# A hybrid block on eight cores: the front's order of work, a semaphore for the triangle, and the masks' sums in bf16

**Profile.** One profiled execution on the slowest core, in us unless ns is written; L12 is line 12 of the kernel. 1 busy time (PEld: TensorE's weight loads), 2 busy tenths in 40 slices (PEclk: granted clock), 3 DMA queues, 4 the chain that ended last, 5 costly groups with the idle time before them and its releaser, 6 DMA issues.

```text
span 117.0 us, 3847 instructions; the slowest of 8 cores (114.3 to 117.0 us)
## 1 busy us (share of the span) xinstructions
PE 100.0 (85%) x1198; PEld 66.7 (57%) x1204; DVE 72.2 (62%) x207; ACT 72.2 (62%) x188; POOL 44.4 (38%) x108
## 2 busy tenths in 40 slices
PE   3999966789898699898798879999979999969881
PEld 0646715266775486476466537666547566848531
DVE  4376779996727336953584586798866999021321
ACT  1232297787964534446259756947588989898130
POOL 7700040059752463444533686226230450324200
PEclk9999999999999977999999999999999999999999
DMA  1826998810000000215233124311520000000000
GB/s 38 187 58 206 224 152 168 125 43 0 0 6 3 6 0 3 60 49 158 63 95 126 34 45 108 108 30 39 143 70 0 6 22 6 6 0 6 0 22 22
DMA packets 6815, 7.13 MB, mean 61 GB/s; under 512 B 3851, under 2 KB 5259, under 8 KB 6796
## 3 DMA queue, kind: packets, MB, share of 16 engines
q1 hardware_dynamic: 6506, 6.64, 24.1%
q10 hardware_dynamic: 290, 0.24, 1.0%
HBM read 4.53 MB, written 1.05 MB: 48 GB/s over the span
## 4 chain that ended last, share of the span: by engine, by line
PE 58%; issue 12%; DVE 9%; ACT 6%; DMA 5%; SPq 5%; POOL 2%; DVEq 1%; ACTq 0%; POOLq 0%
PE ps L1181 9%; PE ps L1164 8%; PE ps L1133 7%; PE ps L1129 5%; PE ps L880 4%; DMA qs<-scratch 4%; ACT probs_ring L836 2%; SPq L516 2%; PE ps L1092 2%; PE ps L962 2%; DMA vrow<-vectors 2%; SPq L511 2%; PE ps L1094 2%; POOL rstd L582 1%; PE ps L1209 1%
## 5 line engine op out<-in xcount | busy, mean ns | idle before, releaser
L1532 DVE TENSOR_REDUCE mrow<-ps 128x1 f32<-128x384 f32 (+3 forms) x44 | 26.1, 636 | 6.6 <-PE ps L1133 6.5
L836 ACT ACTIVATE probs_ring<-ps 128x512 f32<-128x512 f32 (+1 forms) x44 | 22.7, 560 | 2.8 <-PE ps L1164 2.6
L1164 PE MATMUL ps<-qs,ks 128*128 128x128 bf16 x160 | 15.0, 219 | 1.9 <-ACT probs_ring L836 1.6
L663 POOL TENSOR_SCALAR_AFFINE_SELECT probs_ring<-probs_ring 128x512 f32<-128x512 f32 x16 | 10.2, 644 | 15.1 <-ACT probs_ring L836 15.0
L1133 PE MATMUL ps<-ks,qs 128*128 128x128 bf16 (+3 forms) x64 | 15.4, 298 | 0.0
L1164 PEld LDWEIGHTS ps<-qs,ks 128*128 128x128 bf16 x160 | 10.7, 97 | 5.9 <-issue 5.1
L1129 PE MATMUL ps<-cbf 128*128 128x128 bf16 (+2 forms) x44 | 10.7, 243 | 2.2 <-DMA qs<-scratch 1.1
L1181 PE MATMUL ps<-probs_ring,va 128*32 128x128 f32 x320 | 11.3, 276 | 0.1
L880 PE MATMUL ps<-heat 128*128 128x512 bf16 x23 | 8.9, 509 | 1.6 <-POOL heat L533 1.5
L824 ACT ACTIVATE qs<-ps 32x512 bf16<-32x512 f32 x16 | 9.0, 585 | 1.8 <-PE ps L1143 1.6
L1181 PEld LDWEIGHTS ps<-probs_ring,va 128*32 128x32 f32 x320 | 8.1, 109 | 1.9 <-issue 1.3
(11 more groups left out here) (210 smaller groups left out, 209.1 us busy)
## 6 DMA issues: line engine op xcount, KB each, us to landing
ks<-scratch SPq DMA_DIRECT2D x12, 96.0 KB
qs<-scratch SPq DMA_DIRECT2D x4, 288.0 KB
qs<-zeros SPq DMA_DIRECT2D x1, 896.0 KB
scratch<-parts SPq DMA_DIRECT2D x24, 32.0 KB, 1.5
cs<-rope SPq DMA_DIRECT2D x2, 256.0 KB
ks<-head_rows SPq DMA_DIRECT2D x1, 512.0 KB
w<-weights SPq DMA_DIRECT2D x1, 384.0 KB, 4.0
ks<-zeros SPq DMA_DIRECT2D x1, 384.0 KB
```

The lines of the kernel that those rows point to most:

```text
L663: pool.affine_select(diagonal, diagonal, [[0, 4], [1, P]], ALU.is_ge, 0.0, base=0, channel_multiplier=-1).then_inc(causal_ready, 1)
L836: act.activation(probs(c, n * m, m), ps[:, score_bank(c, n), 0:m * (c + 1) * P].rearrange("p (m n) -> p m n", m=m), ACT.Exp, scale=SCALE). ...
L1164: mm = pe.matmul(o[:, i, kt, :], ks[:, kt, h, :], qs[:, c, h, :], start=(i == 0 and kt == 0), stop=True, skip_group_check=True)
L1532: dve.tensor_reduce(mrow[:, c, h:h + m], ps[:, bank, 0:m * width].rearrange("p (m k) -> p m k", m=m), AX.X, ALU.max).then_inc(max_done, 1)
```

**Timings so far.**

| what | value |
|---|---|
| median of three runs | 118.72 us (117.41 to 119.46) |
| profiled execution: its time, its span | 118.64 us, 117.0 us |
| span of the eight cores | 114.3 to 117.0 us |
| TensorE busy | 100.0 us (85%) |
| VectorE, ScalarE busy | 72.2 us (62%) each |
| GpSimd busy | 44.4 us (38%) |

**Computes.**

```python
x = x + deltanet(layernorm(x))        # gated linear attention with decays, then out-projection and a layernorm
x = x + layernorm(x) @ sign(W).T
x = x + causal_attention(layernorm(x))  # 16 heads of 8, rope, softmax, projection
x = x + layernorm(x) @ sign(W).T

# inside deltanet, per token t and head (j: two decay rates)
beta_eff = minimum(sigmoid(beta_t) * r, 0.9999)
S = S * beta_eff + g_t * outer(k_t, v_t);  z = z * beta_eff + g_t * k_t
y_t = sum_j softmax(mix_t)_j * (q_t @ S_j) / (q_t . z_j + 1e-6)
```

**Modification.** In VectorE's set-up, hsum becomes bf16 and is reduced with max, and corner is read from the bf16 identity. The triangle copy gets a semaphore of its own, tri_ready, which the triangle product waits for instead of scan_set. ScalarE waits for the constants only ahead of the first by_head. GpSimd's two norm pieces change places (xnb first, then xb), and VectorE's waits for them follow. TensorE projects queries and keys ahead of values. All four order strings are new.

```diff
 PE_ORDER = (
-    "hhbhhhhhhhfhhhfkkhkuhhhhfhhhkhhhkfddfuddyskuyysdysmdmyykmdhmsyosomymoyodmskwoswoyowyywxxzxwxtzwaatwzaxxz"
-    "xxaxxvtzxxzaavvvtazeaxxvxaxeaxexvexaxeaxxvtxxvxaxeaxaxaaatxeavxxaxeaxaxaeaxaxaxeaxxaxtvxaxaaxaxavaaatvva"
-    "eaaaeaeaaaevvveeeeee"
+    "hhhbhhhhhfhhfhkhkhhhfuhhhhkkkfddfuddyskyuyysdmsdmhykymshhmhdhoysomdmoyymoskwsowoywyyowxxzxxwztwaatwvzxxa"
+    "zaxxvvxvxtxzexaaztaavexaxexxvxaxaexxeaxxvtxxvxaxeaxaxazaxeataevxaxaxaxeaxaxexaxaxavtxaxxaaaxxaxavaaatvva"
+    "eaaaeaaeaaevvveeeeee"
 )
 ACT_ORDER = (
-    "nvsskskkskkkkspssupsyskbkymsmsmmmyommooossomowowoywwoowwzwxxzaxwxzzwazwzaazxxaaexxaaeaaeeaaxeaxaaaaxxeaa"
-    "aaaaeaeaaaaxzxaaaaaaaxeaxaaaeaaaaaeeeee"
+    "nvssksskkkkkksussppssykbkmymsmmsmosmymoosomoowowoywwoowzwwxxzaawxxwzzaazezxxzaaaxxeaaeaeaaxxeawaaaaexxaa"
+    "aaaeeaazaaaxaxaaaaaaaxexaaaaeaaaaaeeeee"
 )
 DVE_ORDER = (
-    "ncncccccgcgcgcgkgcgkgggggkuuqqgsusqqysysysmymyqqymssosommymoyymssqqwsoowyywyxxxxzwwzxxzxxxxxxzzzexxexxzx"
-    "exxxexxxxxxexxexxxexxxxxxexxxxxxxeeeeeeeee"
+    "ncnccccccgggcgggkggkcgugcugkqqssguqqyyysssmmqysyymqsosommymyosymsqsqwoowyyywxxxxzwwzxxzxxxxxexezzzxxzxxe"
+    "xxxxexxxxxxexxeexxxxxxxxexxxxxxxxeeeeeeeee"
 )
 POOL_ORDER = (
-    "bnpbbpbsnuussmvmmsmosoososwowowtttzwtwzwazttzaaattaaaettattaaeattattaaaae"
+    "nvbbpbsbuupsnsmmmmsosoosowsowowttzwttawawzaazttzttaaeattattaeattaattaaaae"
 )
...
-        hsum = sb("hsum", [P, HJ])
+        hsum = sb("hsum", [P, HJ], BF16)
...
+        tri_ready = sem("tri_ready")
...
             def norm(_):
                 yield
+                pool.wait_ge(xn_scan, C)
+                pool.wait_ge(wout_ready, 1)
+                pool.tensor_tensor(xnb[:, :, :], xn[:, :, :], row_vector(vec, VEC_BOUT), ALU.add).then_inc(xb_ready, 1)
+                yield
                 pool.wait_ge(x_in, 16)
                 pool.wait_ge(vec_ready, 1)
                 pool.tensor_tensor(xb[:, :, :], x0[:, :, :], row_vector(vec, VEC_LNB), ALU.add).then_inc(xb_ready, 1)
-                yield
-                pool.wait_ge(xn_scan, C)
-                pool.wait_ge(wout_ready, 1)
-                pool.tensor_tensor(xnb[:, :, :], xn[:, :, :], row_vector(vec, VEC_BOUT), ALU.add).then_inc(xb_ready, 1)
...
             act.preload_act_table_set("natural_log_exp_and_others")
-            act.wait_ge(consts_in, 16)
...
                 for n in range(2):
                     yield
+                    act.wait_ge(consts_in, 16)
                     by_head(act, 0, n)
...
                 pe.wait_ge(alog_ready, 1)
-                pe.wait_ge(scan_set, 1)
+                pe.wait_ge(tri_ready, 1)
...
                 pe.wait_ge(xnt_scan, 1)
                 pe.wait_ge(front_in, 16)
+                pe.matmul(ps[:, BK_Y[1], :], w[:, W_Q:W_Q + D], xnT[:, :], start=True, stop=True).then_inc(qk_ps, 1)
+                yield
+                pe.matmul(ps[:, BK_G, :], w[:, W_K:W_K + D], xnT[:, :], start=True, stop=True).then_inc(qk_ps, 1)
+                yield
                 project(xnT, w[:, W_V:W_V + D], BK_E[0]).then_inc(val_ps, 1)
-                yield
-                pe.matmul(ps[:, BK_Y[1], :], w[:, W_Q:W_Q + D], xnT[:, :], start=True, stop=True).then_inc(qk_ps, 1)
-                yield
-                pe.matmul(ps[:, BK_G, :], w[:, W_K:W_K + D], xnT[:, :], start=True, stop=True).then_inc(qk_ps, 1)
...
                 dve.tensor_reduce(hsum[:, :], ident[:, 0:PARTS * QUAD].rearrange("p (k j) -> p j k", j=HJ),
-                                  AX.X, ALU.add).then_inc(set_dve, 1)
+                                  AX.X, ALU.max).then_inc(set_dve, 1)
...
                 for q in range(NQ):
                     rows = slice(LB * q, LB * q + LB)
-                    dve.tensor_copy(tri_l[rows, :], tri[rows, rows])
+                    ins = dve.tensor_copy(tri_l[rows, :], tri[rows, rows])
+                ins.then_inc(tri_ready, 1)
...
-                corner = ident[last, last]
+                corner = ident_bf[last, last]
...
                 dve.wait_ge(product_ps[c], OUT_PRODUCT)
-                dve.wait_ge(xb_ready, 2)
+                dve.wait_ge(xb_ready, 1)
                 dve.tensor_tensor(hres[:, c, :], quarter(bank, 1), xnb[:, c, :], ALU.add).then_inc(made[c], 1)
                 yield
                 dve.wait_ge(rstd_ready[c], roots(1))
                 dve.wait_ge(hg_ready[c], 1)
+                dve.wait_ge(xb_ready, 2)
```

More of the change, by code:

```diff
@@ L1024, in features @@
                 pe.wait_ge(front_in, 16)
-                project(xnT, w[:, W_V:W_V + D], BK_E[0]).then_inc(val_ps, 1)
-                yield
                 pe.matmul(ps[:, BK_Y[1], :], w[:, W_Q:W_Q + D], xnT[:, :], start=True, stop=True).then_inc(qk_ps, 1)
@@ L1029, in features @@
                 pe.matmul(ps[:, BK_G, :], w[:, W_K:W_K + D], xnT[:, :], start=True, stop=True).then_inc(qk_ps, 1)
+                yield
+                project(xnT, w[:, W_V:W_V + D], BK_E[0]).then_inc(val_ps, 1)
                 yield
```

**After the run.** Run time went up by 1.8%.

| | before | after |
|---|---|---|
| median of four runs | 118.64 us | 120.40 us (120.12 to 120.49) |
| after against before | | 1.0176, 95% interval 1.0121 to 1.0231 |
| profiled execution, slowest span | 118.64 us, 117.0 us | 120.40 us, 118.5 us |
| first hres of tile 0, eight cores | 32.3 to 33.9 us | 30.9 to 31.5 us on six, 32.8 and 32.9 us on two |

The kernel is slower by 1.8%, although its front is faster.

A forecast was written before the change was run, and what follows sets the result against it. VectorE's written order was taken to pace the first 25 us, and TensorE to be busy almost without a break from about 57 us. 0.4 + 0.6 + 0.9 = 1.9 us, 1.7 carried: 117.0 us, range 114.9 to 119.0.

The forecast's parts named there:

- one heating product fewer: TensorE's front: one heating product fewer stands ahead of the transposes, estimated to gain about 0.4 us.
- an ownh operation moved: VectorE's front: one ownh operation of 0.74 us goes from behind the gates into the wait ahead of them, gaining 0.6 us.
- alogm freed of GpSimd's xb: Front, log decays: without GpSimd's xb addition beside it, alogm falls from 1.53 to about 0.6 us, gaining 0.9 us.
- the first am: First masked product inside a block: should start near 23 us instead of 24.83.
- so an earlier front should simply shift the rest: From about 57 us on TensorE is busy almost without a break, so the front's gain should carry through.
- the carrying of 1.7 us to the end: Whole kernel: of the 1.9 us off the profile's path, 1.7 us should reach the end, giving 117.0 us.
- The strongest way to the other side: sgn and neighbours hold back lown and vg, GpSimd hands the first qp over late, the state chain loses 1 us: 119.8 us.
- xnb's collision with vg: Sums for later residuals against gated values: their collision takes back about the 0.6 us that sgn should shrink by.

**Why the prediction was wrong.**

The prediction was 117.0 us with a range up to 119.0; measured were 120.4 us.

**The main cause of the slower time is TensorE's granted clock.** The new order of TensorE's work behind the front leaves it sparse stretches at 50 to 54 and 60 to 63 us, after which the clock fell to 0.50, 1.2 GHz instead of 2.4, on six of eight cores in the profile, on four of them twice and on one for twice as long. The kernel before has such falls too, but fewer: 38 of 552 cores had a mean clock of 0.975 or less in 69 runs, against 20 of 32 after the change. With before's order put back behind the front, no core fell in the profile and the ratio went from 1.0176 to 1.0030. With nothing but five products of zeros in TensorE's waits near 50 us no core fell in the profile either, and it went to 1.0013: more work, and 1.6% less time.

**The front's own gain was there at the first hres, but one of its terms was one core's.** Expected were 1.9 us from one heating product fewer, an ownh operation moved and alogm freed of GpSimd's xb. On the slowest core alogm went from 1.53 to 0.52 us (expected 0.6), and the first am from 24.83 to 23.34 (expected near 23). At the first hres, tile 0's residual sum behind the recurrence, the six cores whose TensorE had its full clock by 10.5 us are at 30.9 to 31.5 us, against 32.3 to 33.9 us for all eight before. That is 1.4 us at the low ends and 2.4 us at the high ends of these ranges. But the 0.9 us for alogm, read from core 4, stood on two of eight cores. Before the change, on core 3 and then on core 6:

```profile
14.28 1.27 POOL L554 TENSOR_TENSOR xb<-x,vec 128x512 f32<-128x512 f32 x1
14.53 1.09 DVE L1411 TENSOR_TENSOR bneg<-bneg,bln 128x64 f32<-128x64 f32 x1 [0.79 <-ACT bln L721]
16.15 0.51 DVE L1416 TENSOR_SCALAR alogm<-bneg 64x192 f32<-64x192 f32 x2
```

```profile
14.51 0.22 DVE L1411 TENSOR_TENSOR bneg<-bneg,bln 128x64 f32<-128x64 f32 x1 [0.80 <-ACT bln L721]
15.28 0.51 DVE L1416 TENSOR_SCALAR alogm<-bneg 64x192 f32<-64x192 f32 x2
16.44 1.28 POOL L554 TENSOR_TENSOR xb<-x,vec 128x512 f32<-128x512 f32 x1
```

xb ran beside alogm on cores 1 and 4 (1.57 and 1.53 us), beside the addition ahead of it on cores 0, 3 and 7 (0.94 to 1.33 us instead of 0.22), and beside neither on cores 2, 5 and 6, where this term had nothing to give. The slow operation follows xb from core to core, so the cause is shown, though no run moved xb alone. The Trainium skill, "SBUF — State Buffer", section "Who interferes with whom", says that some VectorE operations and GpSimd's hold a shared port against each other. These rows agree with it.

**A cost left out: TensorE's new first letters.** The prediction counted one heating product fewer ahead of the transposes as 0.4 us gained and nothing against it. In the kernels with the new first letters, 10 of 40 cores (five profiles) reached the full clock only at 13.8 to 15.1 us, all others by 10.5 us. In the changed kernel's profile the gates' and the queries' products then took 1.90 and 1.91 us instead of 1.06 and 1.02, 1.7 us together. With the first 18 letters of before none of 16 cores rose late (two profiles), nor did any of 8 before the change. The runs without a profile agree: of the cores with a mean clock of 0.995 or more, 74 of 218 spanned 115.8 us or longer in three kernels with the new first letters, and 3 of 113 in the two with before's. Which of those letters matters was not separated; two heating products more elsewhere in the front did not end it. In the three profiles without falls the late cores spanned 116.0 to 117.3 us and the others 114.0 to 114.9. As the slowest of eight cores is the time, one late core in eight hides the front's gain. The Trainium skill, "TensorE: Matmul & The Clock Gate", section "Part 1: The HAM clock gate", says that the window over which the clock gate judges TensorE runs freely and is not reset when a kernel starts. The traces agree: cores with the same program rise at different times, in the changed kernel from 8.3 to 13.9 us.

**The step that failed: "so an earlier front should simply shift the rest", and with it the carrying of 1.7 us to the end.** The rest was not the same work at the same speed. Its order was changed too, in all four strings, and the prediction read none of those letters: it took the middle as TensorE-bound and therefore fixed. One moved letter, the value product of tile 1, had filled a wait of 0.8 us. With it put back alone, only one core instead of five fell near 53 to 55 us, and the ratio was 0.9896 (0.9822 to 0.9970), in few and scattered runs: the median of all four, 118.31 us, is level with the kernel before (118.09).

**With the clock kept, most of the gain still does not reach the end.** With TensorE's first letters put back and twelve products of zeros in the waits, every core kept its clock in the profile and spanned at most 115.6 us; the kernel took 117.29 us against 118.22 before, ratio 0.9944 (0.9902 to 0.9986). That is about 0.7 us (0.0056 of 118.2) of the 1.7 expected, with before's heating ahead of the transposes paid for again. But it is not shown to be the front's. In the runs taken beside these, 44 of 96 cores of the kernel before had a mean clock under 0.99, and its 52 cores at 0.995 or more spanned 114.9 us in the mean, against 115.0 us for the 79 such cores of the changed kernel. Two cores that start alike show the same: core 0 before and core 0 of this kernel both reach the full clock at 8.3 us and lose none before 114 us. Here the first hres is 1.3 us earlier (31.1 against 32.4), attention's first probabilities 0.5 (59.9 against 60.4), and the spans are 114.4 and 114.3 us. With before's order behind the new front a core that starts like them has its first hres 1.5 us earlier its second only 0.5 (38.9 against 39.4) and its end 0.3 (114.0 against 114.3), so the first hres overstates what the front gave. Which waits take the rest up was not separated.

**The strongest way to the other side had another cause.** The prediction's case for a slower kernel was a late qp and a lost microsecond in the state chain, 119.8 us. The time was near; only half of the mechanism came, and it cost nothing there. On the slowest core the first qp began at 24.85 us, 1.55 us later than before, when GpSimd's wait for ScalarE's bend ended (0.77 us) and not one for the output weights. But the first state came at 26.33 us instead of 27.53, and tile 0's hres at 32.8 instead of 33.9 on this core and earlier still on the six that start normally. xnb's collision with vg, counted at 0.6 us, did not happen: xnb ran from 21.97 to 23.26 us, behind the two vg products, which took 0.67 and 0.69 us, as before, and ended at 21.78.

**Open:** what decides a fall. Core 6 of the kernel before was busy for 2.62 of the 4 us from 52 to 56, and its core 5 for 2.36, and both kept their clock; core 4 of the changed kernel, for 2.68 of the 4 us from 50 to 54, lost it. Busy share alone does not tell.

**What to carry to other kernels.**

When an order of work is changed on a kernel that rests on TensorE's full clock, look at the granted clock of every core before looking for a longer chain, and read the level at the start from the durations of equal products on two cores. A piece that fills a TensorE wait can be worth more than its own place in the chain. With the slowest of eight cores as the metric, an effect that strikes one core in four sets the time of nearly every run. Size a term on all cores and not on the slowest alone, and weigh a gain between cores that start alike and keep their clock, at the end and not at the first result behind the change.

**What the hardware showed that was not expected.**

- Products of zeros in waits bought time: five of them, about 1.1 us of TensorE at full speed, took the changed kernel from a ratio of 1.0176 to 1.0013.
- A fall came behind waits of only 0.80 and 0.52 us (core 4, near 54.8 us), and it lasted there until about 61.6 us.
- Falls moved: with the falls near 53 us filled and the start regular, seven of eight cores fell at 48.7 or near 63 us instead, places that had been left unfilled.
- One GpSimd addition of some 1.27 us (xb) slowed a VectorE addition of 128x64 from 0.22 to between 0.94 and 1.33 us on three cores, two operations of 64x192 from 0.51 to 1.53 and 1.57 us together on two, and neither on the last three, with the same program on all eight.
- hsum in bf16 instead of fp32 left the spread of 1024 columns at 0.74 us (ownh), while the copy of the corner, from a bf16 instead of an fp32 source, went from 0.69 to 0.42 us, off the path.
